# Cross-attention and quantised FFN on one core: another order of the work beside the attention, a last half batch in two parts, transposes by DMA

**Profile.** The page is one execution under the profiler, slowest core; times in us unless marked ns, Lnnn a source line. Parts: engine busy times, 40 slices in busy tenths (PEclk is TensorE's granted clock), DMA queues, the critical chain, the costliest instruction groups (busy, mean ns, idle before and its releaser), DMA issues.

```text
span 729.1 us, 11560 instructions
## 1 busy us (share of the span) xinstructions
PE 615.4 (84%) x4058; PEld 260.3 (36%) x4067; DVE 417.6 (57%) x888; ACT 461.6 (63%) x613; POOL 209.8 (29%) x272
## 2 busy tenths in 40 slices
PE   8488588899899879799898879899899889998465
PEld 4223234233444325233344225233344325233213
DVE  5503884894726658448625657438316558572575
ACT  4266357579565767586764876587765767888122
POOL 3113501333131532225131532134232532232110
PEclk9769799899999999999999999899999999999757
DMA  5997821170088711153089600134069600100000
GB/s 142 120 160 126 107 88 35 30 95 1 15 115 111 88 31 48 45 64 46 16 98 113 83 7 16 44 44 63 18 81 130 87 2 16 44 1 31 0 1 29
DMA packets 43911, 43.64 MB, mean 60 GB/s; under 512 B 3979, under 2 KB 43527, under 8 KB 43834
## 3 DMA queue, kind: packets, MB, share of 16 engines
q1 hardware_dynamic: 43834, 42.63, 38.4%
HBM read 12.12 MB, written 4.19 MB: 22 GB/s over the span
## 4 chain that ended last, share of the span: by engine, by line
PE 61%; ACT 14%; issue 11%; DVE 10%; DMA 2%; POOL 1%; SPq 0%; DVEq 0%; ACTq 0%; POOLq 0%
PE psO L1190 18%; PE psS L1205 14%; ACT probs L679 9%; PE psD L1066 8%; PE psD L1100 5%; PE psD L1120 4%; PE psD L1076 4%; PE psD L1135 4%; PE psD L1118 2%; PE psD L1126 2%; DMA k_stack<-k_parts 1%; DVE amax L833 1%; ACT hT L712 1%; DVE hid L844 1%; PE psD L1052 1%
## 5 line engine op out<-in xcount | busy, mean ns | idle before, releaser
L679 ACT ACTIVATE probs<-psS 128x1024 f32<-128x1024 f32 (+3 forms) x384 | 331.0, 908 | 196.9 <-PE psS L1205 195.9
L1205 PE MATMUL psS<-q_stack,k_stack 99*128 99x512 bf16 (+4 forms) x896 | 196.5, 332 | 51.1 <-ACT probs L679 41.7
L624 POOL TENSOR_SCALAR_AFFINE_SELECT probs<-probs 128x512 f32<-128x512 f32 (+2 forms) x160 | 106.3, 676 | 331.6 <-ACT probs L679 331.3
L1190 PE MATMUL psO<-probs,v_aug 128*17 128x512 f32 (+4 forms) x1792 | 181.8, 506 | 0.8 <-DVE o_cols L961 0.5
L1205 PEld LDWEIGHTS psS<-q_stack,k_stack 99*128 99x128 bf16 (+1 forms) x896 | 70.5, 103 | 174.2 <-ACT probs L679 117.9
L1190 PEld LDWEIGHTS psO<-probs,v_aug 128*17 128x17 f32 (+1 forms) x1792 | 37.2, 98 | 91.4 <-issue 80.2
L833 DVE TENSOR_REDUCE amax<-hid 128x32 f32<-128x1024 f32 x44 | 53.2, 1210 | 27.1 <-ACT hid L767 26.5
L767 ACT ACTIVATE hid<-psD 128x512 f32<-128x512 f32 x64 | 36.8, 597 | 38.9 <-PE psD L1120 38.7
L844 DVE TENSOR_TENSOR hid<-hid,magic 128x1024 f32<-128x1024 f32 x44 | 57.3, 1303 | 4.8 <-issue 3.9
L961 DVE STREAM_TRANSPOSE o_cols<-psO 128x512 f32<-128x512 f32 x32 | 22.9, 716 | 64.3 <-PE psO L1190 63.9
L845 DVE TENSOR_TENSOR hq<-hid,magic 128x1024 bf16<-128x1024 f32 x40 | 54.7, 1367 | 1.4
(11 more groups left out here) (93 smaller groups left out, 600.2 us busy)
## 6 DMA issues: line engine op xcount, KB each, us to landing
q_stack<-q_parts SPq DMA_DIRECT2D x96, 128.0 KB, 4.8
k_stack<-k_parts SPq DMA_DIRECT2D x48, 147.2 KB, 7.6
k_stack<-k_parts SPq DMA_DIRECT2D x48, 128.0 KB, 5.8
x_in<-in_x_dram SPq DMA_DIRECT2D x8, 512.0 KB, 4.3
x<-in_x_dram SPq DMA_DIRECT2D x8, 512.0 KB, 5.1
out_dram<-x SPq DMA_DIRECT2D x16, 256.0 KB, 2.1
hid<-in_L_ffn_w_fc_dram SPq DMA_DIRECT2D x1, 1024.0 KB, 17.2
hid<-in_L_ffn_w_proj_dram SPq DMA_DIRECT2D x1, 1024.0 KB, 5.1
```

What stands on the lines that cost most here:

```text
L624: last = pool.affine_select(out=tile, in_=tile, compare_op=ALU.is_ge, fill=0.0, base=first - (P * t - CTX), pattern=[[0, GH], [1, m]], cha ...
L679: act.activation(probs[:, k % PB, 2 * pair:2 * pair + 2, 0:n], psS[:, 2 * pair:2 * pair + 2, 0:n], ACT.Exp, scale=DH ** -0.5).then_inc(pro ...
L1190: last = pe.matmul(psO[SQ * j:SQ * j + VW, first - CHUNK * st.c:first - CHUNK * st.c + n], v_aug[0:rows, v_tile(st.b, st.c, t), GH * st.g ...
L1205: last = pe.matmul(psS[0:rows, j, off:off + n], k_stack[0:ROWS, GH * st.g + j, P * t:P * t + rows], q_heads(0, ROWS, st)[:, j, first - CHU ...
```

**Old kernel.**

| | us |
|---|---|
| median of 3 runs (lowest, highest) | 729.48 (727.83, 732.44) |
| the profiled execution | 730.86 |
| its span in the trace | 729.1 |
| PE, PEld busy | 615.4, 260.3 |
| ACT, DVE, POOL busy | 461.6, 417.6, 209.8 |
| first exponential starts, last one ends | 36.5, 675.9 |

**Computes.**

```python
def _L0_xattn_ref(x, mem, Wq, Wkv, Wout, bout):
    q = x @ Wq
    xc = jnp.concatenate((mem, x), axis=1)
    k, v = jnp.split(xc @ Wkv, 2, axis=-1)
    ...
    mask = j_idx > i_idx + mem_len
    dots = jnp.where(mask[None, None], -jnp.inf, einsum(q, k) * scale)
    out = jnp.einsum('bhij,bhjd->bhid', softmax(dots), v)
    return out @ Wout + bout
...
def _L0_ffn_ref(x, w_fc, b_fc, w_proj, b_proj):
    h = lowprec_linear(x, w_fc, b_fc, 3, 32)
    h = jax.nn.gelu(h, approximate=False)
    return lowprec_linear(h, w_proj, b_proj, 3, 32)
x = x + _L0_xattn_ref(_layernorm(x), ctx_1024, ...)
x = x + _L0_ffn_ref(_layernorm(x), ...)
```

**Patch.** Four things change. (1) `plan()`, with its hand-written offsets and `burst()`, gives way to a table `PLACES` with one entry per batch, in which every item of every kind has its own place, in quarters of a step; `cin`, `wload` and `store` become items of their own. (2) The second half batch of batch 3 is attended as two parts of 256 queries with 4 and 5 steps a group instead of 8, so batch 3 has 52 steps and the kernel 196; `o`, `ln2` to `q2end`, `fc` go by parts, and after the last step only two tiles are left. (3) `hT` is no longer work of PE and ACT: SP issues one transposing DMA per tile from `hq` to `hT`; `proj` waits for its landing, and SP waits, before it issues, for `hq` and for the `proj` that read the buffer before. (4) The middle part is cast by POOL, just before the low part, and no longer by ACT.

```diff
+def parts_of_batch(b):
+    if b == B - 1:
+        return (0, CHUNK), (CHUNK, CHUNK // 2), (N - CHUNK // 2, CHUNK // 2)
+    return (0, CHUNK), (CHUNK, CHUNK)
...
-            for what, hf, s, d in (("kc", 0, -24, 2), ("q", 0, -22, 2), ("k", 0, -18.5, 1.5), ("q", 1, -13.5, 1.5),
-                                   ("k", 1, -10, 2)):
-                unit_at(b, 0, what, hf, s, d)
...
+     "qk": (-24, -20.95, -17.5, -14.5, -10, -7, -1.45, 5, 9), "mid": (-22.5, -20, -17, -12, -8, -2, .5, 7, 11),
...
+     "hT": (32.5, 35.5, 40.1, 40.15, 63.5, 66.5, 69.1, 72.5), "proj": (40, 44, 69, 73.75), "store": (41, 44.1, 70, 74.75)},
...
+     "hT": (32.5, 35.5, 40.1, 40.15, 47.5, 49.5), "proj": (40, 42.75, 51.5), "store": (41, 44, 52)},
...
-IN_BANK = ("wout", "xqT", "fc", "hT", "proj", "ctxT", "xnT", "qk", "v", "flag", "wT")
-BY_ACT = ("ctxT", "xnT", "v", "hT")
+IN_BANK = ("wout", "xqT", "fc", "proj", "ctxT", "xnT", "qk", "v", "flag", "wT")
+BY_ACT = ("ctxT", "xnT", "v")
...
+        def turned(item):
+            return hT_loaded[item[-1] % 2], 16 * (NUMBER[item] // 2 + 1)
...
+                    if kind == "hT":
+                        b, t = item[1:]
+                        number = NUMBER[item]
+                        sp.wait_ge(hq_ready, number + 1)
+                        if number >= 2:
+                            before = ("proj", TILES[number - 2][1], TILES[number - 2][2] // 2)
+                            n, used = BANK[before]
+                            sp.wait_ge(bank_full[n], used + 1)
+                        sp.dma_start_transpose(hT[:, t % 2, :, :], hq[:, t % 2, :]).then_inc(hT_loaded[t % 2], 16)
...
+                    pool.wait_ge(rest_ready, n + 1)
+                    pool.tensor_copy(mid, left).then_inc(mid_ready, 1)
                     pool.wait_ge(mid_ready, n + 1)
                     pool.tensor_tensor(low, left, mid, ALU.subtract).then_inc(parts_ready, 1)
...
-            def middle_part(item):
-                act.wait_ge(rest_ready, NUMBER[item] + 1)
-                _, left, _, mid = parts_places(item)
-                act.copy(mid, left).then_inc(mid_ready, 1)
...
                     if number >= 2:
-                        dve.wait_ge(*taken(TILES[number - 2]))
+                        dve.wait_ge(*turned(TILES[number - 2]))
                     round_off(hid[:, t % SUB, :], hq[:, t % 2, :], HID, dve_hq, 4 * number).then_inc(hq_ready, 1)
...
-                if kind == "hT":
-                    t = item[-1]
-                    pe.wait_ge(hq_ready, NUMBER[item] + 1)
-                    for kk in range(KH):
-                        last = pe.transpose(ps[:, kk * P // 2:(kk + 1) * P // 2].bitcast(BF16),
-                                            hq[:, t % 2, kk * P:(kk + 1) * P], ident_b[:, :])
...
-                        pe.wait_ge(*taken(("hT", b, t)))
+                        pe.wait_ge(*turned(("hT", b, t)))
```

More of the change, by code:

```diff
@@ new lines, in plan, with put @@
+def plan():
+    found = []
+    def put(b, s, *item):
+        found.append((s + b * PER_BATCH, len(found), item))
+    for b in range(B):
+        places = PLACES[min(b, len(PLACES) - 1)]
+        for kind, steps in places.items():
+            for n, s in enumerate(steps):
+                if b >= 2 and kind in ("ln1", "ln1root", "ln1end"):
+                    put(b, s, kind, b, 0)
+                elif kind in ("qk", "mid"):
+                    put(b, s, kind, b, *UNITS_OF[n - len(steps)])
+                elif kind in ("stack",):
+                    put(b, s, kind, b, *STACKS_OF[n - len(steps)])
+                elif kind == "o":
+                    put(b, s, kind, b, n // GROUPS, n % GROUPS)
+                elif kind == "wquant":
+                    put(b, s, kind, n // 2, n % 2)
+                elif kind == "wT":
+                    put(b, s, kind, n // 4, n % 4)
+                elif kind in ("ctxT", "cin", "lateloads", "wload"):
+                    put(b, s, kind, b)
+                elif kind == "fc":
+                    first, tiles = tiles_of(b, n)
+                    for h in range(2 * first, 2 * (first + tiles)):
+                        put(b, s, kind, b, h)
+                else:
+                    put(b, s, kind, b, n + (0 if b else DONE_BEFORE.get(kind, 0)))
+    at = {(k, h): [] for k in range(-1, TOTAL + 1) for h in (0, 1)}
@@ L246, in plan @@
-    end += [("hT", last, TT - 1), ("proj", last, 3)]
-    return at
-def burst(put, b, c, s, places, turned, projected):
-    base = s - s % PER_BATCH if s >= PER_BATCH else 0
-    for n in range(2):
-        put(b, s + n / 2, "xqT", b, 2 * c + n)
-    for n in range(2 * SUB):
-        put(b, s + 1.5, "fc", b, 2 * SUB * c + n)
-    for n in range(SUB):
-        put(b, base + places[2 * n], "hamax", b, SUB * c + n)
-        put(b, base + places[2 * n + 1], "hq", b, SUB * c + n)
-        put(b, base + turned[n], "hT", b, SUB * c + n)
-    for n in range(2):
-        put(b, base + projected[n], "proj", b, 2 * c + n)
+    late = []
@@ new lines, in plan @@
+    for s, _, item in sorted(found):
+        if s >= TOTAL:
+            late.append(item)
+        else:
+            at[math.floor(s), int(2 * s) % 2].append(item)
+    last = B - 1
+    first, tiles = tiles_of(last, len(parts_of_batch(last)) - 1)
+    end = at[TOTAL, 0]
+    end += late
+    end += [("xqT", last, p) for p in range(first // 2, TT // 2)]
+    for t in range(first, TT):
+        end += [("fc", last, 2 * t), ("fc", last, 2 * t + 1), ("hamax", last, t), ("hq", last, t), ("hT", last, t)]
+        if t % 2:
+            end += [("proj", last, t // 2), ("store", last, t // 2)]
@@ L277, in act_plan @@
         for h in (0, 1):
-            late = [it for it in PLAN[k, h] if 0 <= k < TOTAL and it[0] in (*BY_ACT, "qk", "mid")]
+            late = [it for it in PLAN[k, h] if 0 <= k < TOTAL and it[0] in (*BY_ACT, "qk")]
             at[k, h] = held + [it for it in PLAN[k, h] if it not in late]
@@ L723, in parts_places @@
                     full = psD[n][:, 0:2 * CTX].rearrange("p (f n) -> p f n", f=KD)
[L724 to L729 removed]
+                    lead = parts[:, :, 0, 0:CTX]
+                else:
+                    full = psD[n][:, 0:size]
+                    lead = parts[:, hf, 0, at:at + size]
+                return full, lead
             def leading_part(item):
```

285 lines of the change are left out of this document (126 added, 159 removed), and 15 rows, old and new, of the table PLACES.

**After the run.** Change in run time: -3.1%.

| | before | after |
|---|---|---|
| median of 4 runs, us | 728.99 | 706.55 |
| lowest to highest | 727.83 to 732.44 | 706.00 to 712.68 |
| profiled execution, and its span | 730.86, 729.1 | 706.0, 704.3 |

The ratio is 0.969, 95% interval 0.9652 to 0.9728. The forecast was 686: the direction is right, but 22 us were gained where 44 were forecast.

What follows compares the result with a forecast made beforehand. PE was taken as the bound, busy 84%, idle 76.7 us in the loop. From 729.1: -18.3 - 13.5 - 14 + 11.5 - 15.4 + 4 + 2 = -43.7, span 685.4, median about 686; own range 669 to 705 (0.46), wide range 650 to 745.

Steps and rivals of the forecast that it cites:

- transposes off PE and ACT: In the loop, 28 tiles' transposes leave PE, -18.3 us; ACT also loses 32 copies of 1021 ns.
- middle parts to POOL: ACT loses 36 casts, 31 in the loop; POOL gains them, taken as +2 us.
- new places: Loop: 15 us for `kc` and `q`, 9 for the flag, 24 gross, less 10 for new waits: net 14 us gained.
- the split: Last half batch in two parts: loop +11.5 us; the tail's terms together -15.4, its last DMA's +4.2 included.
- the argument with the ports: POOL's casts might lock ports shared with DVE, 0.46 us each, 17 us of DVE over 36 casts, mostly off the path.
- The signs: Last exponential near 647, PE's waits for ACT near 28, transposes landing in 4 to 6 us, `proj` waiting under 5.
- ACT's relief: PE's loop waits for ACT shrink by half of 27.0 us, 13.5, for copies and casts leaving ACT together.
- the rival of the packed PE: New places leave only a third of PE's 76.7 us idle in the loop: 656 us, chance 0.19.
- The transposing DMA: Taken as 5 us per transpose; uncovered waits in the loop cost +4 us, the last one in the tail +4.2.
- the rival in which they become the wait: Transposing DMAs, issued in order on a shared queue, take 10 us each and hold up the kernel: 756 us, chance 0.17.
- The 10 us that new waits take back: Waits of the new order, bounded by 0 and 24 us, taken as 10 off the places' gross gain of 24.
- The sign that I named for a wrong forecast: PE's idle time in the loop above 65 us, in other places, would show the forecast wrong.

Runs made afterwards that it cites:

- clock held: Only the new places left of the change, transposes and casts back, no split, plus 26 unread matmuls ahead of four PE waits: 709.45 us, ratio 0.9711.
- filled stands: Kernel after plus 34 unread matmuls on PE ahead of four waits: 690.16 us; the +15 compares split and unsplit kernels with 20 such matmuls, 679.79 and 667.62.
- the cast's run: Kernel after with the casts of the middle parts back on ACT: 714.01 us, ratio 0.9796.
- the two with transposes on PE: Kernel after with transposes on PE and copies on ACT: 735.52 us, 1.0083; the same with middle-part casts also back on ACT: 739.7 us, 1.0138.
- one number: Kernel after with `o` of the second half batch's first group moved from place 28 to 25 in batches 0 and 1: 692.79 us, ratio 0.9485.

**Why the prediction was half right.**

| step of the prediction | forecast, us | measured, us |
|---|---|---|
| transposes off PE and ACT, with the DMA's waits | -18.3, part of -13.5, +4, and +4.2 in the tail | -27, of it -4.6 in the tail |
| middle parts to POOL | part of -13.5, + 2 | -4 to -8, some -10 at equal clock |
| new places | -14 | -21, clock held |
| the split: loop and its share of the tail | +11.5 and -19.6 | +21.3 and -13.0 (together +15 with filled stands) |
| clock of the bursts | no term | +13.9 in them, 18 in batches 2 and 3 |

The second row has two pairs of runs behind it: the cast's run against after, 0.9796 and 0.969, and the two with transposes on PE, 1.0138 and 1.0083, whose intervals overlap. The rows sum to -27 - 6 - 21 + 8.3 + 18 = about -28 where 22.4 were measured; the other 5 us are not settled, and terms measured in different surroundings need not add up (with 15 for the split the sum is -21).

By these rows the engine moves gave some 11 us more than forecast (33 for 21.6, waits and POOL's 2 included) and the places 7 more, the split 16 to 23 less, and the clock took 18. Without the clock's loss the result would have come out near 686 (690.16 with filled stands), and that would have been luck: a split that loses, covered by moves that gain more.

**What held.** The direction held, and PE's work in the transposes. The tail came out at 38.0 for a forecast 37.8, but this is luck, by two errors that cancel: half the work saved 13.0 and not 19.6 (9.0 with the transposes on PE, 51.7 to 42.7), and the DMA in place of PE's transposes gained 4.6 (42.6 when undone) where I had +4.2. The transposes' price on PE, 20.9 us, came back as 22.7 when they were undone. The new places removed the stand of `q` for `kc` and most of the one before the flag. But of the three stands for `kc` only batch 2's was won (its step fell from 10.93 to 2.81 us): in batches 0 and 1 the stand of `o` came into the same step, 9.87 and 9.59 us long before, 9.96 and 9.59 after. POOL's casts did not lengthen DVE's additions over 1024 columns, as the argument with the ports feared: their mean was 1303 ns before and 1288 after.

**The signs.** Three that I named did not come: the last exponential ended at 666.3 and not near 647, the waits for ACT went far below 28, and `proj` waited for its DMAs for 9.3 us, not under 5, although they landed in 3.1 and not in 4 to 6.

**Too small.** ACT's relief was taken as half of 27.0 us; PE's waits for ACT fell by 31.9. But the places alone bring 21.8 of it, so the casts and copies brought about 10, near the 13.5; that a better order would shorten this ping-pong was excluded by the rival of the packed PE, which called it something no place can undo. That was wrong.

**The transposing DMA.** I took 5 us, between 2.1 and 6.5 + 2 to 3; it landed in 3.1. The upper bound had 102 ns a packet from the queue's mean. The 33792 packets more raised the queue's share from 38.4% of 729.1 to 47.2% of 704.3, which is (332.4 - 280.0) x 16 / 33792 = 25 ns each, so the mean of the packets of before was no price for these, which are a quarter as long (8.39 MB in 33792, against 42.63 MB in 43834). The Trainium skill's 1309 ns for 128 x 128 ("VectorE: DVE Perf Modes", "The three transpose paths"), eight in a row, would have been an estimate of 10.5 us, and this trace disagrees with that use of it. The 261 GB/s that the Trainium skill gives in "DMA: Bandwidth & Descriptors" ("Latency and other measured facts") are an estimate of 1 us for the moving of the 256 KB alone; the trace has 3.1 from issue to landing. PE waited 9.3 us for these DMAs, 2.1 of them in the loop, where I had 4, and 7.2 in the tail, so the rival in which they become the wait falls.

**The step that failed first: the split's +11.5 in the loop.** I priced its work (burst, additions, short steps) and no stand. Its PE work came to 8.6, less than I had; the 12.7 on top are stands, of which three make 11.05: 4.46 and 2.67 us for `xqT` and 3.92 for `o`. A place is counted in steps, and steps of half a chunk are shorter (many take 1.8 us, where the mean of before was 3.33), so DVE has less time up to the same place; that this is the reason was argued and not tested alone. When these stands were moved away, most of the loss came back in other places.

**The step that was missing: the clock.** The prediction read 0.96 to 0.99 in the earlier trace rows as a property of the loop and carried it over. It belongs to an order in which every burst ran at 1.00. In the new order three of seven fall to 0.50, and with fills ahead they don't. That was worth 19 us (0.969 to 0.9426), by size most of what is missing between 706 and 686; the other misses go both ways.

**The 10 us that new waits take back** were a guess within 0 to 24. In batches 0 to 2 the new waits for `psO`, `xqT` and `wout` come to 13.1 + 5.0 + 4.3 = 22.4 us, near the upper bound; the two stands of `o` are 9.3 of it, and one number won 7.8 back. That the places still gave more than forecast goes with the waits for ACT, 21.8 us less with the places alone, which I had not credited to them. The sign that I named for a wrong forecast, PE idle in the loop above 65 us, came out at 64.6 (630.0 of length less 565.4 of PE's work) and so just missed a forecast that was half wrong: at half clock PE is busy, so idle time can't show it.

**What to carry to other kernels.**

Read the granted clock burst by burst and not as a mean: a stretch in which PE is busy for all of its time at 0.50 is a loss that no view of waits names, and a few matmuls that nobody reads in the stand ahead of it are a cheap test of it and sometimes the cure. When work is placed by counting steps, a change of the steps' length moves every place in time; look first at which engine's queue the operation that frees a shared buffer (here `o` for `psO`) stands in, and behind what. Price a moved part by its stands as well as its work, and undo one part at a time: here two parts that looked like gains lost 10 us together, with three bursts at half clock among it, and the two others made the whole result.
